# A four-layer graph network kernel: sums by destination with masks of 32 nodes as TensorE weights, turned by a second product

## The chip, the cores and the metric

The kernel runs on one core of a Trainium2 chip. The metric is the device time of one launch in microseconds (us). A core has TensorE (PE; its weight loads are PEld), VectorE (DVE), ScalarE (ACT), GpSimd (POOL) and SyncE (SP), each with its own in-order program, and 16 DMA engines. TensorE runs at 2.4 GHz or, held back, at 1.2 GHz; the profile gives the mean granted clock of a stretch as a share of 2.4.

## What is computed

Four layers pass messages over one graph of 6,250 nodes and 106,250 edges (padded to 106,624), sorted by destination; features are 256 fp32 numbers. Every layer sums, for each destination node, a message made from the row of the source node, and then does some 256x256 products and norms per node. The line that matters is the sum (layer 0; the others differ in the message):

```python
messages = edge_val[:, None] * embeddings[edge_src]
neighbor_emb = jax.ops.segment_sum(messages, edge_dst, num_segments=embeddings.shape[0])
```

Layer 1 sums the rows themselves. Layer 2 sums relu(x[src] + an edge embedding). Layer 3 splits a row into a scalar part s and three vector parts v1, v2, v3 of 64 each. With four weights tp0 to tp3 per edge and channel (from a small network) and four numbers sh0 to sh3 per edge, the message is 256 numbers: the scalar part is tp0 s sh0 + tp3 (v1 sh1 + v2 sh2 + v3 sh3), and the vector part x is tp1 s sh_x + tp2 v_x sh0.

## The kernel before

Edges are cut into tiles of 128, 17 tiles into an iteration, 49 iterations to a layer. An iteration has six groups of tiles, `GROUPS`: five of three tiles and one of two. GpSimd gathers the 128 source rows of a tile (256 fp32 each) from a table in memory by one indirect DMA per tile (L502) into `rows`. The gather of a group waits until the sum that used those rows in the iteration before is done.

The sum of a tile is a product with a mask: `hot` (L929) is 1 where an edge's destination is the window's start plus w, for w up to `WIN` = 64. The window starts at the group's first destination. For each tile `pe_sum` multiplies with the rows as weights (two halves of 128 columns) and the mask as the moving operand (L574), so the result already has features in partitions and nodes in columns, as `acc` has it; tiles of a group accumulate in PSUM, in `ps_even` and `ps_odd` by turns. VectorE adds the group's window into `acc` (`ve_add`, L955), two groups late.

In layer 3 ScalarE first makes the products v_x sh_x (`act_xp`, L1352, nine small activations a group); VectorE adds the three up and multiplies by the tp weights (`ve_u`, L996 to L1006) into `u_ring`, and makes `hot4`, the mask times sh0 to sh3 (L942). TensorE does two wide and four 64-column-wide matmuls a tile (L580 to L585); the narrow ones write the lower or the upper 64 partitions. The tp weights come from L640 and L641 (`pe_tpw`).

Every engine's order is written out by hand: for each group a loop body calls the edge work, and among it pieces of a node block of the iteration before (`PE_PARTS` and the like give the positions). In layers 2 and 3 TensorE's sum runs one group behind: the step of group k has z (layer 2, L623 to L628) or tp weights (layer 3) of this or the next group, then the sum of group k-1. In layers 0 and 1 it also runs small dummy matmuls on zeros (`pe_keep_warm`, L750) and the small network that makes the inputs of layer 3's tp weights (L600). Engines meet by semaphores that count: `summed`, `added`, `hot_ready`, `u_done`.

A flag is computed first: if the edges of any group reach beyond its window, the whole program runs another path that goes over all windows for each group.

## Time and profile before

| | us |
|---|---|
| median of 3 runs (lowest, highest) | 5413.88 (5405.11, 5414.88) |
| the profiled execution, its time | 5401.84 |
| its span, first to last instruction | 5399.8 |
| PE / PEld / DVE / ACT / POOL busy | 4819.2 / 4070.6 / 3197.4 / 2511.5 / 3296.9 |
| mean granted clock | 0.873 |

The layers follow one another: layer 0 runs from about 124 us of the span to 1203, layer 1 to 2237, layer 2 to 3806, layer 3 to 5332, the rest is setup and a last normalisation. Busy shares over the span mix these four, so they are read layer by layer. The records of a matmul are named by line and by the tile that it writes; a matmul on fp32 leaves two records, each with a weight load, one on rounded fp32 (`rounded`) leaves one. Records of TensorE overlap, since one starts while the one before drains: the time of one is best read from the start of one to the start of the next. "xN" is N records merged into one row.

### The profile page before, as it was taken

To read this page: it belongs to the slowest core of one execution; us is meant where nothing else is said; L and a number is where in the kernel's file an instruction comes from. 1 tells how busy PE (TensorE), PEld (TensorE's weight loads), DVE (VectorE), ACT (ScalarE), POOL (GpSimd) and SP (SyncE) were. 2 spreads that over 40 slices of the span, in tenths; PEclk is the share of its full clock that TensorE was granted. 3 is DMA by queue.
4 is the path that set the end of the run, shared out by engine and by line. 5 is a ranking of instruction groups with operands and counts; after the bars stand their busy time and mean duration, and the time that the engine had idled before them with its cause. 6 is when DMAs were issued, how large, how long until landed. Compare 5 with 4: busy or idle time off the path is not lost.

```text
span 5399.8 us, 123941 instructions
## 1 busy us (share of the span) xinstructions
PE 4819.2 (89%) x33687; PEld 4070.6 (75%) x33883; DVE 3197.4 (59%) x8546; ACT 2511.5 (47%) x6225; POOL 3296.9 (61%) x3343
## 2 busy tenths in 40 slices
PE   2888898889998999899999999999899999999994
PEld 1666666656666666699999999999788888888883
DVE  5344444432333233377777777777587887778776
ACT  2343443433333333366666666666454454445441
POOL 0777777767777777655555555555365665556651
PEclk7898888887888888799999999999787787779776
DMA  5444444445555555544444444444343443334442
GB/s 185 137 144 144 142 144 145 142 123 157 165 167 161 163 165 165 149 123 119 122 120 119 122 119 120 122 118 122 97 125 115 122 133 116 115 118 133 118 118 68
DMA packets 470945, 715.32 MB, mean 132 GB/s; under 512 B 154099, under 2 KB 363636, under 8 KB 470772
## 3 DMA queue, kind: packets, MB, share of 16 engines
q0 software_dynamic: 159936, 436.95, 28.4%
q1 hardware_dynamic: 185300, 142.92, 9.0%
q10 hardware_dynamic: 125664, 134.92, 7.6%
q8 instruction: 19, 0.31, 0.0%
q14 instruction: 26, 0.21, 0.0%
HBM read 598.82 MB, written 115.61 MB: 132 GB/s over the span
## 4 chain that ended last, share of the span: by engine, by line
PE 54%; issue 14%; POOL 12%; DVE 9%; DMA 7%; DVEq 3%; ACT 1%; SPq 1%; POOLq 0%; ACTq 0%
POOL rows L502 12%; PE ps_odd L574 6%; DMA rows<-table,idx 4%; PE ps_even L574 4%; PE ps_even L580 3%; PE ps_edge L600 3%; PE ps_node L518 3%; PE ps_edge L628 3%; PE ps_node L519 3%; PE ps_edge L627 3%; PE ps_edge L626 3%; PE ps_edge L640 2%; PE ps_edge L750 2%; PE ps_even L582 2%; PE ps_odd L580 2%
## 5 line engine op out<-in xcount | busy, mean ns | idle before, releaser
L502 POOL DMA_INDIRECT rows<-table,idx x3332 | 3295.3, 989 | 1910.8 <-issue 1060.7
L1352 ACT ACTIVATE arena<-rows,sh 128x64 f32<-128x64 f32 x2499 | 629.1, 335 | 654.3 <-PE ps_even L585 350.6
L574 PEld LDWEIGHTS ps_even<-hot,rows 128*128 128x128 f32 x5292 | 727.2, 211 | 131.8 <-DVE acc L955 50.0
L574 PE MATMUL ps_even<-hot,rows 128*128 128x64 f32 x5292 | 720.2, 291 | 50.1 <-DMA rows<-table,idx 25.6
L574 PEld LDWEIGHTS ps_odd<-hot,rows 128*128 128x128 f32 x4704 | 608.5, 200 | 120.3 <-issue 52.4
L574 PE MATMUL ps_odd<-hot,rows 128*128 128x64 f32 x4704 | 607.8, 279 | 37.6 <-DMA rows<-table,idx 33.8
L600 PE MATMUL ps_edge<-arena,m_sums 128*128 128x384 f32 (+1 forms) x882 | 458.8, 638 | 113.5 <-DMA arena<-in_rbf 113.2
L984 DVE SCALAR_TENSOR_TENSOR rows<-ps_edge,ew,rows 128x256 f32<-128x256 f32 x833 | 393.8, 482 | 246.6 <-PE ps_edge L628 208.4
L750 PE MATMUL ps_edge<-zeros,ident 128*128 128x512 bf16 x1568 | 495.1, 416 | 15.3 <-issue 6.4
L929 DVE TENSOR_TENSOR hot<-iota,rel 128x192 f32<-128x192 f32 (+1 forms) x1176 | 391.1, 343 | 152.3 <-PE ps_even L585 56.8
L627 PE MATMUL ps_edge<-wc_lo,split 128*128 128x256 f32 x1666 | 469.4, 282 | 0.0
L626 PE MATMUL ps_edge<-wc_hi,split 128*128 128x256 f32 x1666 | 468.6, 281 | 0.0
L628 PE MATMUL ps_edge<-wc_hi,split 128*128 128x256 f32 x1666 | 468.2, 281 | 0.0
L1325 ACT ACTIVATE arena<-ps_edge 128x384 f32<-128x384 f32 x441 | 216.7, 492 | 516.0 <-PE ps_edge L600 515.6
L1374 ACT ACTIVATE rows<-rows 128x768 f32<-128x768 f32 (+1 forms) x294 | 238.0, 809 | 368.5 <-DVE rows L984 368.5
L1368 ACT ACTIVATE split<-ps_edge,be 128x384 fp32r<-128x384 f32 (+1 forms) x590 | 330.4, 560 | 124.8 <-PE ps_edge L611 124.6
L976 DVE TENSOR_TENSOR arena<-arena 128x384 fp32r<-128x384 f32 x147 | 82.4, 561 | 509.0 <-ACT arena L1325 508.9
L750 PEld LDWEIGHTS ps_edge<-zeros,ident 128*128 128x128 bf16 x1764 | 178.8, 111 | 216.7 <-issue 130.3
L1369 ACT ACTIVATE arena<-ps_edge,be 128x384 f32<-128x384 f32 (+1 forms) x590 | 332.8, 564 | 0.0
L623 PE MATMUL ps_edge<-bc,ones 128*128 128x256 f32 x833 | 267.7, 321 | 69.0 <-DVE rows L984 67.9
L600 PEld LDWEIGHTS ps_edge<-arena,m_sums 128*128 128x128 f32 (+1 forms) x882 | 179.9, 235 | 187.6 <-issue 152.7
L627 PEld LDWEIGHTS ps_edge<-wc_lo,split 128*128 128x128 f32 x1666 | 315.7, 189 | 0.0
(212 smaller groups left out, 10473.1 us busy)
## 6 DMA issues: line engine op xcount, KB each, us to landing
r<-arena ACTq DMA_DIRECT2D x294, 192.0 KB
r_sb<-r SPq DMA_DIRECT2D x294, 192.0 KB
rows<-table,idx POOLq DMA_INDIRECT x3332
arena<-in_raw SPq DMA_DIRECT2D x496, 96.0 KB
h_t_in<-h_t ACTq DMA_DIRECT2D x196, 128.0 KB
h_t<-h_new_t ACTq DMA_DIRECT2D x147, 128.0 KB
table<-t_out ACTq DMA_DIRECT2D x98, 128.0 KB
arena<-in_rbf SPq DMA_DIRECT2D x147, 48.0 KB
```

The costliest lines, as they stand in the source:

```text
L502: pool.indirect_dma_start(rows[:, t, :], None, table[l], bass.IndirectOffsetOnAxis(ap=idx[:, t:t + 1], axis=0)).then_inc(rows_in[k], 16)
L574: mm = pe.matmul(out[:, c, :], rows[:, t, c * P:(c + 1) * P], hot[:, t, :], start=(first and c == 0), stop=last, skip_group_check=True)
L600: pe.matmul(ps_edge[:, m % 2, 0:MW], w[:, :], src, start=True, stop=True).then_inc(mlp_mm[stage], 1)
L626: pe.matmul(z, rounded(r_hi[:, k % 2, c, cols]), rounded(wc_hi[:, c, :]), start=False, stop=False)
L627: pe.matmul(z, rounded(r_hi[:, k % 2, c, cols]), rounded(wc_lo[:, c, :]), start=False, stop=False)
L628: mm = pe.matmul(z, rounded(r_lo[:, k % 2, c, cols]), rounded(wc_hi[:, c, :]), start=False, stop=(c == 1))
L750: pe.matmul(ps_edge[:, 3, :], ident[:, 0:P // 2].bitcast(BF16), zeros[:, :, :].rearrange("p c n -> p (c n)").bitcast(BF16), start=True, st ...
L929: ve.tensor_tensor(hot[:, t0:t0 + n, :], iota[:, :].unsqueeze(1).broadcast_to([P, n, WIN]), where.unsqueeze(2).broadcast_to([P, n, WIN]), ...
L984: ve.scalar_tensor_tensor(out=rows[:, t, :], in0=ps_z[:, t % 2, :], scalar=ew[:, bass.ds(i * TPI + t, 1)], in1=rows[:, t, :], op0=ALU.mult ...
L1352: ins = act.activation(u_ring[:, ring_of(k) + t - t0, 5 + x, :], rows[:, t, (1 + x) * C:(2 + x) * C], ACT.Identity, scale=sh[:, t, 1 + x:2 ...
L1368: act.activation(rounded(r_hi[:, k % 2, c, 0:n * P]), ps_edge[:, c, 0:n * P], ACT.Relu, bias=be1[:, c:c + 1])
L1369: act.activation(r_full[:, c, 0:n * P], ps_edge[:, c, 0:n * P], ACT.Relu, bias=be1[:, c:c + 1]).then_inc(r_done, 1)
```

## The change

The window is 32 nodes instead of 64. The mask becomes the weights (32 columns) and the rows the moving operand (256 columns). The three tiles of a group write three different quadrants of 32 partitions of one PSUM tile `ps_sum`, each for itself. ScalarE copies the up to 96 partitions to SBUF (`act_parts`). A second product, `pe_fold`, has these 96x128 halves as weights and `stacked`, the 32x32 identity four times one above the other, as the moving operand; it adds the tiles up and turns the result, so that `ve_add` finds features in partitions again, now 32 columns wide. The fold is issued one group later in layers 0 and 1, two later in layers 2 and 3. GpSimd makes `stacked` in the setup.

In layer 3 the products v_x sh_x on ScalarE go away. VectorE makes tp3 v_x for each x, and TensorE multiplies each with its own `hot4` mask, so the dot product is done in the accumulation. Per tile these are one matmul of 256 columns and three of 128.

```diff
-WIN = 64
+WIN = 32
...
+        ps_parts = ps_sum[:, 0, :]
+        ps_acc = ps_fold[:, :, 0:WIN]
...
-                sp.wait_ge(xp_done, (it - layer_its[3][0]) * NG + groups[-1] + 1)
-                pass_waits(sp)
...
-            if nw == 1:
-                pe.wait_ge(added, it * NG + k - 1 + NG)
+            pe.wait_ge(parts_out, (it * NG + k) * nw + w + NG * nw)
+
+            def part(j):
+                return ps_parts[j * WIN:(j + 1) * WIN, :]
+
+            if l < 3:
+                for j in range(n):
+                    mm = pe.matmul(part(j), hot[:, t0 + j, :], rows[:, t0 + j, :], start=True, stop=True, skip_group_check=True)
             else:
...
+                for j in range(n):
+                    q = ring_of(k) + j
+                    pe.matmul(part(j), hot4[:, q, 0, :], u_ring[:, q, 0:4, :], start=True, stop=False, skip_group_check=True)
+                for x in range(3):
+                    for j in range(n):
+                        q = ring_of(k) + j
+                        out = part(j).rearrange("p (b c) -> p b c", c=C)[:, 0:2 + x:1 + x, :]
+                        mm = pe.matmul(out, hot4[:, q, 1 + x, :], u_ring[:, q, 4 + x:8:3 - x, :], start=False, stop=(x == 2),
+                                       skip_group_check=True)
             mm.then_inc(summed, 1)
+
+        def pe_fold(pe, it, k, w, nw):
+
+
+            n = GROUPS[k][1]
+            g = (it * NG + k) * nw + w
+            pe.wait_ge(parts_out, g + 1 + NG * nw)
+            pe.wait_ge(added, g + NG * nw)
+            for c in range(2):
+                mm = pe.matmul(ps_acc[:, c, :], parts[0:n * WIN, k % 2, c * P:(c + 1) * P], stacked[0:n * WIN, :],
+                               start=True, stop=True, skip_group_check=True)
+            mm.then_inc(folded, 1)
...
+                if l >= 2:
+                    pe_fold_behind(pe, it, k, 2, first)
                 node(2 * k)
                 if l < 2:
                     pe_keep_warm(pe, WARM[l])
                     pe_sum(pe, l, it, k, 0, 1)
+                    pe_fold_behind(pe, it, k, 1, first)
...
-                ve.wait_ge(summed, g + 1 + NG)
+                ve.wait_ge(folded, g + 1 + NG)
...
-            ve.tensor_tensor(u[:, :, 0:8:4, :], tp[:, 0:n, 0:2, :], x[:, :, 0:1, :].broadcast_to([P, n, 2, C]), ALU.mult)
...
+            ve.tensor_tensor(u[:, :, 0:8:7, :], tp[:, 0:n, 0:2, :], x[:, :, 0:1, :].broadcast_to([P, n, 2, C]), ALU.mult)
             ve.tensor_tensor(u[:, :, 1:4, :], tp[:, 0:n, 2:3, :].broadcast_to([P, n, 3, C]), x[:, :, 1:4, :], ALU.mult)
...
-            ve.tensor_tensor(xc, tp[:, 0:n, 3, :], xc, ALU.mult).then_inc(u_done, 1)
+            ve.tensor_tensor(u[:, :, 4:7, :], tp[:, 0:n, 3:4, :].broadcast_to([P, n, 3, C]), x[:, :, 1:4, :], ALU.mult).then_inc(u_done, 1)
...
+        def act_parts(act, it, k, w, nw):
+
+
+            n = GROUPS[k][1]
+            g = (it * NG + k) * nw + w
+            act.wait_ge(summed, g + 1 + NG * nw)
+            act.wait_ge(folded, g - 1 + NG if nw == 1 else g + NG * nw)
+            act.copy(parts[0:n * WIN, k % 2, :], ps_parts[0:n * WIN, :]).then_inc(parts_out, 1)
...
                 if l == 2:
                     node(2 * k)
                     act_relu_msg(act, i, k)
+                    act_parts_behind(act, it, k, first)
                     act_x_hi(act, *ahead(i, k + 3))
                     node(2 * k + 1)
```

TensorE in layer 3, one tile before, from the program's order (`arena` holds `u_ring` and `hot4`):

```order
L580 MATMUL ps_even<-arena 128x64
L581 MATMUL ps_even<-arena 128x64
L582 MATMUL ps_even<-hot,arena 64x64
L583 MATMUL ps_even<-arena 64x64
L584 MATMUL ps_even<-arena 64x64
L585 MATMUL ps_even<-arena 64x64
```

TensorE in layer 3 now, the tp weights of a group, the fold of the group two before and the whole sum of the group before:

```order
L664 MATMUL ps_edge<-m_hi,r_sb 128x256
L665 MATMUL ps_edge<-m_lo,r_sb 128x256
L600 MATMUL ps_fold<-stacked,parts 128x32 x2
L583 MATMUL ps_sum<-arena 32x256 x3
L588 MATMUL ps_sum<-arena 32x128 x3
L588 MATMUL ps_sum<-arena 32x2x64 x6
```

Three such tiles of six matmuls are now one block of twelve, in four rounds over the quadrants, with two matmuls of the fold ahead.

VectorE in layer 3, one step before:

```order
L996 TENSOR_TENSOR arena<-arena 128x3x64
L999 TENSOR_TENSOR arena<-ps_edge,rows 128x6x64
L1002 TENSOR_TENSOR arena<-arena 128x3x64
L1003 TENSOR_TENSOR arena<-ps_edge,rows 128x3x192
L1006 TENSOR_TENSOR arena<-ps_edge,arena 128x3x64
L929 TENSOR_TENSOR hot<-iota,rel 128x192
L942 TENSOR_TENSOR arena<-hot,sh 128x768
L955 ISA
L955 TENSOR_TENSOR acc<-acc,ps_even 128x2x64
```

And one step now:

```order
L1029 TENSOR_TENSOR arena<-ps_edge,rows 128x3x2x64
L1030 TENSOR_TENSOR arena<-ps_edge,rows 128x3x192
L1031 TENSOR_TENSOR arena<-ps_edge,rows 128x3x192
L960 TENSOR_TENSOR hot<-iota,rel 128x96
L973 TENSOR_TENSOR arena<-hot,sh 128x384
L986 ISA
L986 TENSOR_TENSOR acc<-acc,ps_fold 128x2x32
```

Three products of the step have become one, the masks are half as wide, and the add reads the fold's result.

TensorE in layer 2 now, around one sum:

```order
L652 MATMUL ps_edge<-wc_hi,split 128x256
L597 REGISTER_ALU
L600 MATMUL ps_fold<-stacked,parts 128x32 x2
L570 REGISTER_ALU
L579 MATMUL ps_sum<-rows,hot 32x256 x3
L629 REGISTER_ALU
L632 ISA
L634 MATMUL ps_edge<-split,we_hi 128x384
```

Between the last product of z (L652) and the next group's first (L634) stood six matmuls of the sum; now the fold and three.

## Rows read from the trace of the kernel before

**Rows 1.** By stretch: PE, PEld, DVE, ACT, POOL busy, granted clock, DMA share, GB/s

```profile
300.00:1100.00 800.00, 717.26 (x3967) 530.12 (x4041) 342.54 (x1127) 327.94 (x525) 606.58 (x636) 0.90 0.49 143
1300.00:2100.00 800.00, 732.20 (x3719) 544.15 (x3792) 249.22 (x819) 272.23 (x485) 607.09 (x634) 0.84 0.56 163
2400.00:3600.00 1200.00, 1146.87 (x8730) 1103.72 (x8728) 899.84 (x2115) 779.82 (x1618) 653.62 (x655) 1.00 0.41 120
4000.00:5200.00 1200.00, 1134.21 (x10160) 994.72 (x10158) 958.26 (x2550) 583.66 (x2298) 722.72 (x689) 0.81 0.41 121
```

**Rows 2.** Gathers in layers 0 and 3: busy, mean ns; idle before, releasers

```profile
L502 POOL DMA_INDIRECT rows<-table,idx x636 | 607.5, 955 | 193.7 <-issue 178.8 <-DMA idx<-in_src 6.7 <-PE ps_odd L574 6.7
L502 POOL DMA_INDIRECT rows<-table,idx x689 | 722.9, 1049 | 476.7 <-PE ps_even L585 188.9 <-issue 187.9 <-PE ps_odd L585 99.8
```

**Rows 3.** Waits in layer 3 (first) and layer 2: total us, times, longest

```profile
POOL rows L502 <- PE ps_even L585: 217.1, 93, 4.0
...
PE ps_edge L623 <- DVE rows L984: 65.2, 91, 2.3
```

**Rows 4.** Two stretches of layer 3, columns as in rows 1

```profile
4600.00:4800.00 200.00, 190.54 (x1620) 166.99 (x1620) 154.02 (x406) 93.05 (x366) 113.24 (x108) 0.77 0.39 116
4800.00:5000.00 200.00, 188.42 (x1843) 165.59 (x1841) 169.33 (x455) 105.21 (x415) 129.20 (x124) 0.89 0.44 130
```

**Rows 5.** TensorE in order of time, one sum of layer 2: start us, us

```profile
2802.45 1.45 PE L574 MATMUL ps_odd<-hot,rows 128*128 128x64 f32 x12
2803.70 0.43 PE L610 MATMUL ps_edge<-split,we_hi 128*128 128x384 f32 x1
```

**Rows 6.** TensorE in order of time, fp32 matmuls of 256 columns

```profile
2813.11 0.60 PE L518 MATMUL ps_node<-w_all,q_t 128*128 128x256 f32 x2
2813.54 0.59 PE L519 MATMUL ps_node<-w_all,q_t 128*128 128x256 f32 x2
```

**Rows 7.** TensorE in order of time, one tile of layer 3

```profile
4650.44 0.43 PE L580 MATMUL ps_even<-arena 128*128 128x64 f32 x2
...
4651.03 0.27 PE L582 MATMUL ps_even<-hot,arena 128*64 128x64 f32 x1
4651.04 0.27 PE L583 MATMUL ps_even<-arena 128*64 128x64 f32 x1
...
4651.20 0.22 PE L584 MATMUL ps_even<-arena 128*64 128x64 f32 x1
...
4651.26 0.22 PE L584 MATMUL ps_even<-arena 128*64 128x64 f32 x1
...
4651.41 0.43 PE L580 MATMUL ps_even<-arena 128*128 128x64 f32 x2
```

**Rows 8.** TensorE in order of time, tp weights of two groups of layer 3

```profile
4655.03 0.39 PE L640 MATMUL ps_edge<-m_hi,r_sb 128*128 128x256 f32 x1
...
4656.44 0.28 PE L641 MATMUL ps_edge<-m_lo,r_sb 128*128 128x256 f32 x1
```

**Rows 9.** VectorE in order of time, one step of layer 3

```profile
4876.42 0.34 DVE L929 TENSOR_TENSOR hot<-iota,rel 128x192 f32<-128x192 f32 x1
4876.80 0.96 DVE L942 TENSOR_TENSOR arena<-hot,sh 128x768 f32<-128x768 f32 x1
...
4877.87 0.35 DVE L996 TENSOR_TENSOR arena<-arena 128x192 f32<-128x192 f32 x1
4878.14 0.55 DVE L999 TENSOR_TENSOR arena<-ps_edge,rows 128x384 f32<-128x384 f32 x1
...
4878.88 0.75 DVE L1003 TENSOR_TENSOR arena<-ps_edge,rows 128x576 f32<-128x576 f32 x1
4879.54 0.34 DVE L1006 TENSOR_TENSOR arena<-ps_edge,arena 128x192 f32<-128x192 f32 x1
4879.81 0.35 DVE L929 TENSOR_TENSOR hot<-iota,rel 128x192 f32<-128x192 f32 x1
```

**Rows 10.** ScalarE's copy out of PSUM in layer 3, 128x256: busy, mean ns

```profile
L1403 ACT COPY y_t<-ps_tp 128x256 f32<-128x256 f32 x47 | 16.4, 349 | 0.0
```

114 lines of the change are left out of this document (52 added, 62 removed).

## The prediction

> **What bounds the kernel now.** I read the busy time by stretch first, one stretch inside each layer [rows 1]. A gather count per stretch turns into a time per iteration, since every iteration has 17 gathers: layer 0 800 us x 17/636 = 21.4 us, layer 1 21.5 us (634 gathers), layer 2 1200 x 17/655 = 31.1 us, layer 3 1200 x 17/689 = 29.6 us; each layer has 49 iterations. Two limits show. In layers 0 and 1 it is GpSimd's issue of the gathers: one takes 0.955 us and 0.30 us pass to the next [rows 2], 17 x 1.255 = 21.3 us, which is the whole iteration. There TensorE, 0.90 busy, could be quicker without effect. In layers 2 and 3 TensorE is busy for 0.95 of the time, and GpSimd waits for TensorE's sums (217 us in layer 3) [rows 3]. In layer 3 the granted clock is 0.81, and the rate follows it: 108 gathers in 200 us at 0.77, 124 at 0.89 [rows 4]. So only TensorE's work in layers 2 and 3 can bring time, until the gathers are the bound there too. In layer 3 a gather takes 1.049 us, so that floor is 17 x 1.35 = 22.9 us.
>
> **Sums of layers 0 to 2.** Before, a group of three tiles is 6 fp32 matmuls of 64 columns with 128 columns of weights, each with two records: 12 records, 2802.45 to 2803.70, 1.25 us at full clock [rows 5], about 0.104 us a record. That is the loading of weights more than the 64 columns. Now a tile is one matmul of 256 columns with the 32-column mask as weights. A 256-column fp32 matmul takes 0.43 us at full clock (2813.11 to 2813.54 is two records of one; the next follows at once) [rows 6]. If the three tiles of a group run side by side, a group is 0.43 us. Evidence that they can: layer 3 already pairs 64-column weights in two halves of the array, L582 and L583 start 0.01 us apart, though in program order one stands behind the other, and the next pair follows after 0.06 us, 4651.20 to 4651.26 [rows 7]. By the 0.43 us of [rows 6] a record of 64 fp32 columns needs 0.054, so a pair one after the other would need 0.107. Three at once is not in the trace; bounds are 0.43 (all three) and 1.28 us (one after another). I take 0.43, as two streams of different data show no slowing.
>
> Going to narrow tiles and back costs something: a tile of layer 3 takes 0.97 us (4650.44 to 4651.41), its 4 wide records are 4 x 0.104 and its four pairs of narrow ones 4 x 0.06 (4651.20 to 4651.26), together 0.66; about 0.32 is left for the two changes [rows 7]. Now this comes once a group. The fold adds two fp32 matmuls of 32 columns with 128-column weights, 4 records at 0.104 = 0.42 us. Sum: 0.43 + 0.32 + 0.42 = 1.17 us, for the two-tile group too, where 8 records took 0.83. Per iteration 6 x 1.17 = 7.0 against 5 x 1.25 + 0.83 = 7.1: **nothing gained or lost** in layers 0 to 2 on TensorE. Bounds for layer 2: changes of mode at nothing, -1.9 us an iteration, which I hold for unlikely; one after another, a group is 1.28 + 0.74 = 2.02 and the two-tile one 1.6 us, +4.6.
>
> **Sums of layer 3.** Before: 17 x 0.97 = 16.5 us at full clock. Now 12 matmuls a group in four rounds over the quadrants: one round of 256 columns, 0.43, three of 128 columns, 0.21 each, so 1.07 us, plus 0.32 and 0.42: 1.81 us a group, 10.9 us an iteration. That saves **5.6 us at full clock**. The rest of TensorE's work there is 34 records of L640/L641 at 0.118 (4655.03 to 4656.44 is 12 steps, the first with a refill) [rows 8] = 4.0 us, and the node block's 2.4: four fp32 matmuls of 256 columns at 0.43 and six of 128 or less at some 0.11. Before 22.9 us; divided by 0.81 that is 28.3, and the busy row has 1134/1200 x 29.6 = 28.0, so the account closes. Now 17.3 us. The clock after is not known. Layers 0 and 1, which run at the gathers' pace with TensorE partly waiting, have 0.90 and 0.84 [rows 1]; I take 0.87: 19.9 us, under the floor of 22.9.
>
> **VectorE in layer 3.** From the hot mask at 4876.42 to the next at 4879.81 a step is 3.39 us [rows 9]. Removed are three operations on 192 columns (the two sums L996 and L1002 and the product L1006; L996 to L999 is 0.27 start to start). Added is one product of 576 columns, 0.66 like L1003 to L1006. The product with sh (L942) has 384 columns for 768: 0.96 becomes about 0.55, which L999 takes for 384. The hot mask and the add have half their columns, an estimated 0.1 less each. Per step -0.81 + 0.66 - 0.41 - 0.15 = -0.7 us, 2.7 us; over 17/3 steps 4 us less, so busy 23.6 us an iteration (958/1200 x 29.6) goes to some 19.5. **ScalarE** loses its 51 small activations an iteration (L1352), most of 584/1200 x 29.6 = 14.4 us, and gets six copies of at most 96x256 out of PSUM, 0.35 us as L1403 [rows 10], 2.1 us. It is no limit there. The same copies are new in layers 0 to 2: ScalarE has 20.2 of 31.1 us busy in layer 2, so 22.3 now.
>
> **The new waits.** The fold needs the copy, and the copy needs the sum. TensorE folds group k-2 (k-1 in layers 0 and 1) after it has done other work, z of a whole group in layer 2 (21 records like those of [rows 8], 2.5 us), so the copy, 0.35 us and two handovers, is over. Behind the copy on ScalarE stand the rounding of the raw attributes two groups ahead and the first ReLUs; they come up to 0.4 us later and have the time of a step of 5 us. VectorE's add now waits for the fold, which in layer 2 stands right behind z and ends before the message step of the last tile does. A sum waits for the copy of the group before, as ps_sum is single. I cost all these at nothing in layer 2, at +0.5 us an iteration (+25 us) where they are not covered. VectorE gets 1 us lighter there, which may return some of TensorE's 65 us of waits for it [rows 3]. The mask's width of 32 nodes suits: 384 edges at 17 a node span 23 nodes, and the widest group of these inputs has 27.
>
> **What is late next in layer 3.** The gathers' floor is 22.9 us, TensorE has 19.9 and VectorE 19.5 of it, both in program order. Layers 2 and 3 today leave TensorE (1200 - 1147)/1200 x 31.1 = 1.4 and by the same sum 1.6 us an iteration of idle time [rows 1]. I add 1.1 us: **24.0 us** instead of 29.6, 5.6 x 49 = -274 us. Of SyncE's queue only a wait goes: the sh load no longer waits for ScalarE's products. GpSimd's three small adds in the setup lie beside the loads. The sh load of a second half now comes just in time behind the gathers; that is in the 1.1. Closing folds add 1 to 2 us a layer, +6. Layers 0, 1, 2, setup and final: 0.
>
> **Sum.** The profiled execution has 5401.8 us around a span of 5399.8; 5401.8 - 274 + 6 = 5134. The median of the runs is 12 us over the profiled one, so about **5145 us**.
>
> **Rivals.**
> *Layer 3 falls short of the gathers' pace.* The clock stays at the lowest of [rows 4], 0.77, TensorE needs 17.3/0.77 = 22.5 us, and of the chain sum, copy, fold, add some 0.65 us a group is uncovered (the copy's 0.35 and two handovers of about 0.15): 22.5 + 3.9 = 26.4 us, -157 us instead of -274: 5262. For: three engines within a tenth or so of one pace, all in program order. Against: TensorE does other work between sum and fold, and the layers with more idle time have 0.84 and 0.90.
> *The quadrants hinder each other.* Three streams take 1.5 times one: layer 2 +0.21 x 6 x 49 = +63, layer 3 TensorE (17.3 + 3.2)/0.87 = 23.6 and waits, 25.2 us, +59: 5267. For: no row has three streams; against: the pairs. The Trainium skill, page TensorE: Matmul & The Clock Gate, Part 3, gives 2.38 times for three 32-column tiles at 512 columns, not 3; by that page a round would stretch by 1.26, an estimate of +33 us in layer 2 while layer 3 keeps the gathers' pace, 5178. No row here shows three tiles.
> *The quadrants run one after another: slower.* Layer 2 +4.6 us an iteration (+227). Layer 3: 17 x 1.07 + 6 x 0.74 + 6.4 = 29.0 us of work, with 1.6 of waits 30.6 us at full clock and 33.8 at 0.9 (+49 to +206). Layers 0 and 1 have 19.2 x 0.90 = 17.2 and 19.7 x 0.84 = 16.5 us of work at full clock; with 4.6 more 21.8 and 21.1, which at 0.9 to 1.0 is +20 to +230. Together 5414 + 296 to + 663: 5710 to 6080, say 5880. The point from which the whole is slower than before: a round that takes 1.9 times a single one (126 us per unit in layer 2, 360 per unit in layer 3 from 1.4 on, against 274).
> *The change does not do what it says.* If one group spanned over 32 nodes the program would run the all-windows path, many times slower; the inputs exclude it.
>
> **Chances.** Forecast 0.56; short of pace 0.20; hindering 0.13; one after another 0.08; within noise for reasons not seen 0.03. Low end: layer 3 at its floor 22.9 (-328) and 1 us an iteration from layer 2 (-49), 5414 - 377 + 6 = 5043. High end: short of pace, the uncovered 25 us and hindering of about half of 1.5 in layer 2, 5262 + 25 + 50, 5340. Faster 0.88, same 0.03, slower 0.09, where 0.2% (11 us) is about what the measurement tells apart.
>
> **What would show it.** In the profile after: the records of the layer 0 to 2 sum (L579) for the three tiles starting 0.01 us apart (right) or 0.2 us apart (wrong); from the first of L579 to the next full-width matmul 0.75 us at full clock; the fold (L600) 0.42; layer 3 with over 800 gathers in 1200 us and GpSimd's idle time put to issue, not to ps_sum; layer 2 at 655 gathers in 1200 us give or take 15; layers 0 and 1 unchanged at 635 in 800 us. It would be wrong if waits on parts or ps_fold stood among TensorE's or VectorE's longest, or if layer 2 went by more than 2 us an iteration either way.

## The result and the profile after

| | before | after |
|---|---|---|
| median of the runs beside each other, us | 5409.49 | 5209.41 (5207.88 to 5212.39) |
| ratio, 95% interval | | 0.9634 (0.9615 to 0.9652) |
| span of the profiled execution | 5399.8 | 5209.1 |
| mean granted clock | 0.873 | 0.877 |

The kernel is 3.7% faster. The range, 5040 to 5340 us, held the time; the forecast of 5145 lay 64 us too low. By stretch, columns as in [rows 1]; the last stretch is another one than there, because layer 3 now ends near 5100:

```profile
300.00:1100.00 800.00, 726.27 (x3658) 345.83 (x3657) 296.81 (x1118) 398.77 (x744) 607.47 (x633) 0.85 0.50 143
1300.00:2100.00 800.00, 734.72 (x3426) 365.45 (x3426) 222.48 (x819) 346.81 (x708) 606.53 (x636) 0.82 0.57 164
2400.00:3600.00 1200.00, 1083.69 (x7874) 894.73 (x7873) 813.75 (x1995) 793.54 (x1742) 585.52 (x618) 1.00 0.39 113
3950.00:4950.00 1000.00, 850.92 (x8680) 667.82 (x8681) 817.28 (x2114) 156.02 (x493) 706.56 (x721) 0.87 0.52 151
```

Layers 0 and 1 still make 633 and 636 gathers in 800 us. Layer 2 made 655 in 1200 us before and makes 618 now: it is **slower**. Layer 3 makes 721 in 1000 us, where the kernel before made 573 in the same stretch. For exact figures I took the starts of the gathers from each trace, first gather of the third iteration to first gather of the 48th, over 45. All runs below are told in these numbers:

| us an iteration | layer 0 | layer 1 | layer 2 | layer 3 | median, us |
|---|---|---|---|---|---|
| before | 21.44 | 21.47 | 31.13 | 29.45 | 5409 |
| after | 21.51 | 21.44 | 32.97 | 23.73 | 5209 |
| forecast | 21.4 | 21.5 | 31.1 | 24.0 | 5145 |

Layer 3 gave 5.72 x 49 = 280 us and layer 2 took 1.84 x 49 = 90 us back. That is the whole difference: -280 + 90 is -190, and the spans differ by 191.

TensorE in order of time, after, around a sum of layer 2 and one of layer 3 (xN: N records in one row):

```profile
2801.01 0.53 PE L600 MATMUL ps_fold<-stacked,parts 96*128 96x32 f32 x4
2801.47 0.63 PE L579 MATMUL ps_sum<-rows,hot 128*32 128x256 f32 x6
2802.03 0.44 PE L634 MATMUL ps_edge<-split,we_hi 128*128 128x384 f32 x1
...
4507.00 0.63 PE L583 MATMUL ps_sum<-arena 128*32 128x256 f32 x6
4507.45 0.83 PE L588 MATMUL ps_sum<-arena 128*32 128x128 f32 x18
4508.22 0.38 PE L664 MATMUL ps_edge<-m_hi,r_sb 128*128 128x256 f32 x1
...
4509.02 0.53 PE L600 MATMUL ps_fold<-stacked,parts 96*128 96x32 f32 x4
4509.39 0.68 PE L525 MATMUL ps_node<-w_all,h_t_in 128*128 128x256 f32 x2
```

The layer 2 sum takes 0.56 us from its start to the next product, the fold 0.46. Together they are 1.02 us instead of the 1.25 of [rows 5], a little better than the 1.17 forecast. In layer 3 the sum is 4507.00 to 4508.22 = 1.22 us (forecast 1.39) and the fold 0.37. So TensorE's work did not make layer 2 slower: it is busy there for 1083.69 of 1200 us where it was busy for 1146.87, and by iteration that is about 29.8 us both before and after. It waits, 3.2 us an iteration instead of 1.4. From the longest waits of layer 2, after, 2400 to 3600 us (engine, line, what it waited for; us in total, times, longest):

```profile
POOL rows L509 <- PE ps_sum L579: 473.0, 210, 4.6
...
DVE split L994 <- ACT split L1365: 160.8, 181, 1.7
...
PEld ps_edge L647 <- DVE rows L1015: 143.7, 146, 1.6
PE ps_edge L647 <- DVE rows L1015: 115.3, 109, 1.4
...
ACT parts L1374 <- PE ps_sum L579: 51.8, 76, 0.8
```

The same stretch of the kernel before:

```profile
PE ps_edge L623 <- DVE rows L984: 52.8, 76, 1.1
DVE split L963 <- ACT split L1340: 50.3, 153, 0.7
```

VectorE waits three times as long for ScalarE's rounding of the raw attributes (L1365, `act_x_hi`), and TensorE twice as long for VectorE's messages. The timeline of one such place, after, ScalarE and VectorE beside TensorE's sum:

```profile
2812.24 0.84 ACT L1394 ACTIVATE rows<-rows 128x768 f32<-128x768 f32 x1 [2.18 <-DVE rows L1015]
...
2812.47 0.59 PE L526 MATMUL ps_node<-w_all,q_t 128*128 128x256 f32 x2
...
2812.99 0.63 PE L579 MATMUL ps_sum<-rows,hot 128*32 128x256 f32 x6
...
2813.68 0.37 ACT L1374 COPY parts<-ps_sum 96x256 f32<-96x256 f32 x1 [0.59 <-PE ps_sum L579]
...
2813.95 0.51 ACT L1365 CAST split<-arena 128x384 fp32r<-128x384 f32 x1
...
2814.49 0.56 DVE L994 TENSOR_TENSOR split<-arena,split 64x384 fp32r<-64x384 f32 x1 [1.69 <-ACT split L1365]
```

ScalarE is done with the ReLU near 13.1, stands 0.59 us until TensorE's sum is there (TensorE had the node block's products, L525 and L526, ahead of it), copies, and only then rounds. VectorE's L994 (`ve_x_lo`, the rest that the rounding left off) waits for the rounding, 1.69 us, and behind L994 stand the addition and the next group's messages.

### The profile page after: what moved, and what is told of

It is laid out like the page before. It is cut to its first block, busy times and chain, and to the rows that moved or that the text cites. A ratio compares the mean times of both kernels' runs of the same rounds, so it can differ in the third digit from the quotient of the medians.

```text
span 5209.1 us, 117164 instructions
## 1 busy us (share of the span) xinstructions
PE 4451.0 (85%) x30257; PEld 2963.8 (57%) x30257; DVE 2859.2 (55%) x7958; ACT 2260.2 (43%) x4902; POOL 3210.4 (62%) x3346
## 4 chain that ended last, share of the span: by engine, by line
PE 44%; issue 16%; POOL 10%; DVE 10%; DMA 10%; ACT 4%; DVEq 3%; SPq 1%; ACTq 1%; POOLq 0%
POOL rows L509 10%; DMA rows<-table,idx 5%; PE ps_fold L600 5%; PE ps_sum L579 5%; PE ps_edge L624 4%; PE ps_edge L778 3%; PE ps_edge L652 3%; PE ps_edge L651 3%; PE ps_edge L650 3%; PE ps_edge L647 2%; PE ps_node L525 2%; PE ps_sum L588 2%; DMA arena<-in_rbf 2%; PE ps_node L526 2%; PE ps_sum L583 2%
## 5 line engine op out<-in xcount | busy, mean ns | idle before, releaser
L509 POOL DMA_INDIRECT rows<-table,idx x3332 | 3208.1, 963 | 1813.9 <-issue 1016.2
L1374 ACT COPY parts<-ps_sum 96x256 f32<-96x256 f32 (+1 forms) x1176 | 427.8, 364 | 1797.0 <-PE ps_sum L588 983.0
L600 PEld LDWEIGHTS ps_fold<-stacked,parts 96*128 96x128 f32 (+1 forms) x4704 | 674.6, 206 | 461.8 <-issue 378.5
L600 PE MATMUL ps_fold<-stacked,parts 96*128 96x32 f32 (+1 forms) x4704 | 755.5, 285 | 140.7 <-DVE acc L986 117.1
L986 DVE TENSOR_TENSOR acc<-acc,ps_fold 128x64 f32 x1176 | 260.1, 221 | 829.4 <-PE ps_fold L600 752.9
L579 PE MATMUL ps_sum<-rows,hot 128*32 128x256 f32 x4998 | 613.2, 428 | 44.7 <-DMA rows<-table,idx 44.2
L778 PE MATMUL ps_edge<-zeros,ident 128*128 128x512 bf16 x1764 | 570.4, 439 | 0.0
L652 PE MATMUL ps_edge<-wc_hi,split 128*128 128x256 f32 x1666 | 468.3, 281 | 0.0
L579 PEld LDWEIGHTS ps_sum<-rows,hot 128*32 128x32 f32 x4998 | 138.3, 113 | 415.2 <-issue 385.4
L960 DVE TENSOR_TENSOR hot<-iota,rel 128x96 f32<-128x96 f32 (+1 forms) x1176 | 290.5, 252 | 65.7 <-issue 45.7
L650 PEld LDWEIGHTS ps_edge<-wc_hi,split 128*128 128x128 f32 x1666 | 315.6, 189 | 0.0
```

The source lines that it names most:

```text
L509: pool.indirect_dma_start(rows[:, t, :], None, table[l], bass.IndirectOffsetOnAxis(ap=idx[:, t:t + 1], axis=0)).then_inc(rows_in[k], 16)
L579: mm = pe.matmul(part(j), hot[:, t0 + j, :], rows[:, t0 + j, :], start=True, stop=True, skip_group_check=True)
L600: mm = pe.matmul(ps_acc[:, c, :], parts[0:n * WIN, k % 2, c * P:(c + 1) * P], stacked[0:n * WIN, :], start=True, stop=True, skip_group_che ...
L650: pe.matmul(z, rounded(r_hi[:, k % 2, c, cols]), rounded(wc_hi[:, c, :]), start=False, stop=False)
L652: mm = pe.matmul(z, rounded(r_lo[:, k % 2, c, cols]), rounded(wc_hi[:, c, :]), start=False, stop=(c == 1))
L778: pe.matmul(ps_edge[:, 3, :], ident[:, 0:P // 2].bitcast(BF16), zeros[:, :, :].rearrange("p c n -> p (c n)").bitcast(BF16), start=True, st ...
```

## The experiments

**Theory.** Layer 2 lost its 1.84 us by ScalarE's order: the copy, with its wait for TensorE's sum, stands ahead of the rounding, and the rounding feeds VectorE at once. **Rival:** copy, fold and the changes of the array's form cost by their own work, wherever they stand. A second question is where layer 3's gain comes from (the masks as weights, the narrower window, or the dot product's move), and a third is what bounds layer 3 now.

**Rounding first.** In layer 2:

```diff
                     act_relu_msg(act, i, k)
-                    act_parts_behind(act, it, k, first)
                     act_x_hi(act, *ahead(i, k + 3))
+                    act_parts_behind(act, it, k, first)
                     node(2 * k + 1)
```

> One edit to the changed kernel: in layer 2 ScalarE does the rounding of the raw attributes (x_hi of group k+3) ahead of its copy of the three partial sums, not behind it. Theory A (order): layer 2 went from 31.2 to 33.1 us an iteration because the copy waits for TensorE's sum, which stands behind the node blocks' matmuls, and the rounding, VectorE's x_lo and all that stands behind x_lo on VectorE wait with it. Then layer 2 comes back to 30.5 to 31.2 us, the wait of VectorE's x_lo falls from 186 us towards the 63 us of before, and the time is 5209 - 49 x 2.2 = about 5100 us (5085 to 5125). Theory B (work): the fold's two matmuls, the copy and the two changes of the array's form cost TensorE and ScalarE what layer 2 lost, wherever they stand. Then the time stays within 15 us of 5209. Theory C (new wait): the copy, now later, makes TensorE's fold or next sum wait instead; the sum is two groups from its fold, so at most some 0.4 us of a group's 5.5 us is uncovered: 5209 to 5260 us.

Measured: 5127.38 us, ratio to the kernel before 0.9485 (0.9464 to 0.9506). Layer 2 takes 31.23 us an iteration, the others are as they were (21.48, 21.42, 23.77). One row by stretch of this run, and the waits in 2400 to 3600 us:

```profile
2400.00:3600.00 1200.00, 1133.62 (x8315) 941.12 (x8313) 870.56 (x2111) 840.95 (x1841) 633.41 (x652) 1.00 0.41 120
```

```profile
PE ps_edge L647 <- DVE rows L1015: 65.2, 77, 1.0
DVE split L994 <- ACT split L1365: 48.3, 114, 0.7
...
ACT parts L1374 <- PE ps_sum L579: 22.6, 76, 0.4
```

Two lines in another order are worth 82 us. Both waits are back near those of before. The time lies 2 us above theory A's range and far from B's and C's: the rounding's place was the fault, and TensorE's waits in this stretch show no new one for the copy.

**The copy twice.** The opposite dose, in layer 2, with the rounding where the change put it:

```diff
+            if twice:
+                act.copy(spare_copy[0:n * WIN, :], ps_parts[0:n * WIN, :])
             act.copy(parts[0:n * WIN, k % 2, :], ps_parts[0:n * WIN, :]).then_inc(parts_out, 1)
```

> One edit to the changed kernel: in layer 2 ScalarE copies the partial sums twice in each group, first into a tile that nobody reads, which puts some 0.35 us more behind the wait for TensorE's sum and ahead of the rounding of x_hi. Theory A (order): all that stands behind the copy comes later by that much in most groups, up to 6 x 0.35 = 2.1 us an iteration, 49 iterations: 5209 + 50 to 100 = 5260 to 5310 us. Theory B (the work of TensorE is what was lost): ScalarE has some 11 of 33 us free in an iteration of layer 2, so the second copy fits in and the time stays at 5205 to 5225 us.

Measured: 5284.59 us, ratio 0.9775 (0.9753 to 0.9797), 75 us over the changed kernel. Layer 2 takes 34.45 us, 1.48 more, 0.25 a group for a copy of 0.36; ScalarE is busy for 811 of 1200 us there and had room by the share. In this run's waits of the same stretch the chain lengthened link by link:

```profile
DVE split L995 <- ACT split L1366: 205.2, 174, 3.1
...
PE ps_edge L648 <- DVE rows L1016: 140.6, 104, 1.7
```

Theory A holds at both doses, B (the work alone) fails at both.

**The change in layer 3 alone.** Layers 0 to 2 sum as before, with windows of 32; no copy, no fold there:

```diff
+            if l < 3:
+                pe.wait_ge(added, it * NG + k - 1 + NG if nw == 1 else (it * NG + k) * nw + w + NG * nw)
+                out = ps_old(k)
+                for t in range(t0, t0 + n):
+                    first, last = t == t0, t == t0 + n - 1
+                    for c in range(2):
+                        mm = pe.matmul(out[:, c, :], rows[:, t, c * P:(c + 1) * P], hot[:, t, :],
+                                       start=(first and c == 0), stop=last, skip_group_check=True)
+                mm.then_inc(summed, 1)
+                return
...
-                    act_parts_behind(act, it, k, first)
                     act_x_hi(act, *ahead(i, k + 3))
```

> The change in layer 3 alone: windows are 32 columns everywhere, but layers 0 to 2 sum as the kernel before does (rows as weights, the mask's 32 columns passed, no copy by ScalarE, no fold). Theory A (order of ScalarE in layer 2): without the copy layer 2 is back at its 31.2 us an iteration or a little under, layer 3 stays at 23.9: 5209 - 49 x 1.9 = about 5116 us (5090 to 5130). Rival (the narrow window or the pace of transfers slowed layer 2, not copy and fold): layer 2 stays at 33.1 and the time at 5195 to 5220 us.

Measured: **5100.46 us**, ratio 0.9433 (0.9411 to 0.9454). Layer 2 takes 30.75 us, layer 3 23.77. So layers 0 to 2 are better off without the turned sum, though it takes less of TensorE (1.02 us a group; in this run 12 records of 32 columns take 1.26): layer 2 is 0.48 us an iteration quicker than with the rounding first, and layers 0 and 1 sit at the gathers' pace either way (21.49, 21.44). With windows of 32 the old sum gives 30.75 us, so what the change put on top in layer 2 is 2.22 us, not 1.84: 1.74 by the place of the rounding and 0.48 that copy and fold cost even with the rounding first. The narrow window hid 0.38 of it.

**The narrow window alone.** The kernel before with `WIN = 32` (and the sizes of two buffers that follow from it):

```diff
-WIN = 64
+WIN = 32
```

> The kernel before with its windows at 32 columns instead of 64 and nothing else of the change: rows stay the loaded side of the array, no quadrants, no fold, layer 3's dot product on ScalarE. Theory A (loading bounds): in layers 2 and 3 each product of the sum costs its load of 128 columns twice, some 0.21 us, whatever the 64 or 32 columns passed, so TensorE's sums stay as long; VectorE's masks get cheaper, which no layer waits for much. The time is 5370 to 5415 us, layer 3 at 29.0 to 29.7 us an iteration. Rival (columns bound): the sums shrink with the columns, layer 3's six products a tile from 2.8 to some 1.6 us a group; then layer 3 falls to about 24 us and most of the gain needs no quadrants: 5100 to 5200 us.

Measured: 5437.03 us, ratio 1.0065 (1.0039 to 1.009), 0.65% slower. Layer 2 gains a little (30.74 us, as in the run above), and layer 3 **loses**, 30.57 us. A tile of layer 3 in order of time and the row by stretch:

```profile
4650.80 0.41 PE L580 MATMUL ps_even<-arena 128*128 128x32 f32 x2
...
4651.72 0.41 PE L580 MATMUL ps_even<-arena 128*128 128x32 f32 x2
```

```profile
3950.00:4950.00 1000.00, 993.81 (x8186) 919.38 (x8185) 670.31 (x2046) 470.35 (x1853) 535.95 (x553) 0.68 0.40 116
```

At full clock a tile costs 0.92 us against 0.97 in [rows 7]: half the columns save next to nothing, as the forecast assumed. That it is the loading of weights which costs instead is the reading left, not something that this run shows by itself. But the granted clock of the stretch is 0.68, where the kernel before had 0.81 in the same stretch, and TensorE does not pause (994 of 1000 us busy). The rival (columns bound) is refuted. My expectation missed the sign: it had no term for the clock, and the rows show no other thing that got worse.

**One quadrant for all.** In layers 0 to 2 the three tiles of a group are multiplied into the same quadrant (two partial sums of three are left out; one more matmul in the setup fills the quadrants that no tile writes):

```diff
-                    mm = pe.matmul(part(j), hot[:, t0 + j, :], rows[:, t0 + j, :], start=True, stop=True, skip_group_check=True)
+                    mm = pe.matmul(part(0), hot[:, t0 + j, :], rows[:, t0 + j, :], start=True, stop=True, skip_group_check=True)
```

> The changed kernel with the three tiles of a group in layers 0 to 2 all multiplied into the first quadrant's 32 partitions instead of three quadrants (the other two partial sums are left out, so the output is not the reference's); layer 3 as it is. The instructions are the same in number and size, only their place in the array differs. Theory A (quadrants run side by side): the six records of a sum, 0.56 us in the changed kernel's trace, now run one after another, 3 x 0.43 and the change of form, about 1.4 us; layer 2, bound by TensorE, gets up to 6 x 0.85 = 5 us an iteration longer, 36 to 38 us, and layers 0 and 1 some of it too: 5400 to 5750 us. Rival (the short time of the sum has nothing to do with quadrants, 32 loaded columns are simply cheap): the sum stays at 0.56 us and the time within 20 us of 5209.

Measured: 5420.54 us, ratio 1.0042 (1.0029 to 1.0055), 211 us over the changed kernel. Layer 2 takes 37.43 us, layers 0 and 1 21.53 and 21.39. The sum in order of time, and layer 0 by stretch:

```profile
2804.65 1.48 PE L580 MATMUL ps_sum<-rows,hot 128*32 128x256 f32 x6
2806.06 0.44 PE L635 MATMUL ps_edge<-split,we_hi 128*128 128x384 f32 x1
```

```profile
300.00:1100.00 800.00, 784.28 (x3571) 400.57 (x3644) 292.90 (x1113) 397.66 (x741) 607.48 (x632) 1.00 0.51 143
```

The same six records take 1.41 us instead of 0.56. The difference, 0.85, is two rounds of the 0.43 of [rows 6]: with each tile in a quadrant of its own, three cost about what one costs. What is over, 1.41 - 3 x 0.43 = 0.12 us, is an estimate of the price of both changes of form; it takes the 0.43 of full-width weights for a 32-column tile as well. The edit moves the place in the array and the partitions written together, so it can't tell which of the two makes the tiles wait for each other. The Trainium skill, page TensorE: Matmul & The Clock Gate, Part 3, gives 2.38 times for three 32-column tiles at 512 columns. As a whole, form included, the ratio here is 1.41/0.56 = 2.5, close to it; with 0.12 us taken off both it is 2.9, so the missing part lies in the form and not in the rounds, if the form costs the same in both runs. Layer 2 pays 4.46 us an iteration of the 4.7 added (five groups with two rounds more, one with one). Layers 0 and 1 pay nothing, and in layer 0 the granted clock went from 0.85 to 1.00 while TensorE was busy for 784 us of 800 instead of 726.

**The dot product back on ScalarE.** Quadrants and fold everywhere, but layer 3's products by ScalarE and VectorE as before, and TensorE multiplies 256 and four times 64 columns. Its part of the edit (ScalarE's and VectorE's instructions are those of the kernel before):

```diff
-                for x in range(3):
+                for x in range(4):
                     for j in range(n):
                         q = ring_of(k) + j
-                        out = part(j).rearrange("p (b c) -> p b c", c=C)[:, 0:2 + x:1 + x, :]
-                        mm = pe.matmul(out, hot4[:, q, 1 + x, :], u_ring[:, q, 4 + x:8:3 - x, :], start=False, stop=(x == 2),
-                                       skip_group_check=True)
+                        s = hot4[:, q, x, :] if x else hot[:, t0 + j, :]
+                        out = part(j)[:, x * C:(x + 1) * C]
+                        mm = pe.matmul(out, s, u_ring[:, q, 4 if x else 5, :], start=False, stop=(x == 3),
+                                       skip_group_check=True)
```

> The change without its second half: 32-column masks as weights in three quadrants and the fold in all layers, but layer 3's dot product stays with ScalarE's nine products a group and VectorE's five instructions, as in the kernel before; TensorE multiplies 256 and four times 64 columns a tile instead of 256 and three times 128. Theory A (layer 3's gain is TensorE's, by the masks as weights): the sum costs TensorE no more than the 1.22 us of the changed kernel, layer 3 runs at 24 to 25 us an iteration, and the move of the dot product adds little: 5205 to 5260 us. Theory B (the move is needed too): ScalarE's nine products stand in the same queue as its copy of the partial sums, and VectorE keeps its 3.1 us or more a group; layer 3 lies at 26 to 28 us: 5310 to 5420 us.

Measured: 5236.6 us, ratio 0.97 (0.9675 to 0.9725): 27 us over the changed kernel by the medians, 32 by the iterations (layer 3 at 24.39 us). Of layer 3's 5.72 us an iteration 5.06 come with windows of 32 and the masks as weights (the window alone cost 1.12), 0.66 with the dot product's move. ScalarE is busy for 652 of 1000 us there and its copy still comes in time: the fold waits 21.5 us for it in 1000, 19.1 in the changed kernel. Theory A.

**What bounds layer 3 now.** Four edits on the kernel with the change in layer 3 alone (5100 us), the first and the fourth each with a second on top. Its trace has this once an iteration; TensorE in order of time, then VectorE, and the row by stretch:

```profile
4203.27 0.28 PE L678 MATMUL ps_edge<-m_lo,r_sb 128*128 128x256 f32 x1
4205.40 0.63 PE L613 MATMUL ps_fold<-stacked,parts 64*128 64x32 f32 x4 [1.85 <-DVE acc L1007]
...
4208.42 0.58 PE L677 MATMUL ps_edge<-m_hi,r_sb 128*128 128x256 f32 x1 [0.60 <-DVE arena L1052]
4208.81 0.42 PE L678 MATMUL ps_edge<-m_lo,r_sb 128*128 128x256 f32 x1
4209.02 0.41 PE L677 MATMUL ps_edge<-m_hi,r_sb 128*128 128x256 f32 x1
```

```profile
4203.57 0.56 DVE L988 TENSOR_TENSOR arena<-hot,sh 128x384 f32<-128x384 f32 x1
4205.12 0.22 DVE L1007 TENSOR_TENSOR acc<-acc,ps_fold 128x64 f32 x1 [1.00 <-issue]
```

```profile
3950.00:4950.00 1000.00, 852.83 (x8720) 666.09 (x8714) 820.35 (x2138) 159.12 (x504) 689.00 (x711) 0.88 0.52 150
```

TensorE stands 1.85 us at the fold, since `ps_fold` is single and VectorE's addition of the group ahead stands behind `load_starts`, 1.00 us of "issue". After it and a second pause of 0.60 TensorE's records step by 0.21 us, not 0.12: the lower of the two levels, 1.2 and 2.4 GHz.

First, the fold behind the sum:

```diff
-                if l == 3:
-                    pe_fold_behind(pe, it, k, 2, first)
                 node(2 * k)
...
                     pe_sum(pe, l, it - 1, NG - 1, 0, 1)
+                if l == 3:
+                    pe_fold_behind(pe, it, k, 2, first)
```

> The kernel with the change in layer 3 alone (5100 us), and one more edit: in layer 3 TensorE does a step's sum before the fold of the group ahead of it, not behind it. In its trace TensorE waits once an iteration about 1.85 us in front of the fold for VectorE's addition, which stands behind a load of the window starts (1.0 us), and its next products run at the lower clock (0.41 us a record instead of 0.28). Theory A (this wait is on the path): the sum fills the wait, layer 3 goes from 23.8 to about 22 us an iteration, 5100 - 49 x 1.5 = 5025 us (5000 to 5060). Theory B (VectorE, 2.6 us a group and 82% busy, and the gathers' 21.4 us set the pace): TensorE only waits elsewhere, 5085 to 5110 us.

Measured: 5253.44 us, ratio 0.9734 (0.9707 to 0.9762), **slower by 153**; layer 3 at 26.86 us. Both theories miss. The wait changed sides; the row by stretch and waits of this run, 3950 to 4950 us:

```profile
3950.00:4950.00 1000.00, 833.05 (x7652) 642.95 (x7650) 715.63 (x1875) 139.41 (x442) 597.95 (x625) 0.82 0.46 132
```

```profile
DVE acc L1007 <- PE ps_fold L613: 199.2, 73, 3.4
...
PE ps_edge L677 <- DVE arena L1052: 125.3, 73, 2.4
...
PEld ps_fold L613 <- DVE acc L1007: 33.8, 37, 1.0
```

Now VectorE waits for the fold, its products come late, and TensorE waits for these. These waits are the smaller part of the 3.09 us an iteration: over the same 45 iterations as in the table TensorE's idle time rises by 0.97 us (3.54 to 4.51) and its busy time by 2.13 (20.22 to 22.35), with the same instructions at a granted clock of 0.82 instead of 0.88. On top of this run, the load of the starts moved behind the last addition of the iteration before:

```diff
                 if k == 0 and l == 3:
-                    starts = load_starts(ve, i, NG)
+                    starts = load_starts(ve, i, NG) if first else loaded_starts(ve, NG)
...
                     ve_add(ve, l, it, k - LAG, 0, 1, starts[k])
+                if l == 3 and k == NG - 1:
+                    fetch_starts(ve, i + 1, NG)
```

> The kernel of the run before (fold behind the sum in layer 3), and in layer 3 VectorE loads the window starts of the next iteration at the end of the last group instead of ahead of its first addition. Theory A (VectorE's 1 us in front of the addition is what makes everything in the first group late): 10 to 40 us less than the run before. Theory B (VectorE waits for nothing else at the end of the iteration either, the load costs its 1 us wherever it stands): within 8 us of the run before.

Measured: 5233.14 us (5216.62 to 5252.57), ratio 0.9685 (0.9652 to 0.9718); layer 3 at 26.93 in the profiled run. 20 us less by the medians, but the runs spread over 36 us and the trace, which is that of the slowest of them (5252.57), shows no shorter iteration: unclear between A and B. Its row by stretch:

```profile
3950.00:4950.00 1000.00, 888.61 (x7623) 677.81 (x7622) 716.92 (x1878) 138.46 (x439) 595.32 (x626) 0.75 0.46 131
```

The edit did take pauses away, 4.51 to 3.02 us an iteration of TensorE's idle time, and the granted clock fell from 0.82 to 0.75: busy time rose from 22.35 to 23.91 us and took all of it back.

Second, the fold moved the other way:

```diff
+                if l == 3:
+                    pe_fold_behind(pe, it, k, 2, first)
                 if l == 3 and k == 0:
                     pe_tpw(pe, i, 0)
                 elif l == 3 and k + 1 < NG:
                     pe_tpw(pe, i, k + 1)
-                if l == 3:
-                    pe_fold_behind(pe, it, k, 2, first)
```

> The kernel with the change in layer 3 alone (5100 us), with layer 3's fold moved the other way: ahead of the step's products of tpw instead of behind them, some 1.4 us earlier in TensorE's queue. Theory A (VectorE's addition waits for the fold, 56 us in 73 waits of 1000 us, and that wait is on the path): layer 3 gets up to 1 us an iteration shorter, 5055 to 5095 us. Theory B (TensorE then waits for VectorE's addition of the group before, in front of tpw instead of behind it, and VectorE's products come later): layer 3 gets 1 to 3 us longer, 5150 to 5250 us.

Measured: 5254.76 us, ratio 0.9719 (0.9703 to 0.9736), layer 3 at 26.91. Theory B, a little above its price: the wait of TensorE's fold for the addition rises from 78 to 112 us of 1000, and that for ScalarE's copy from 26 to 107 (waits, same stretch):

```profile
PE ps_fold L613 <- DVE acc L1007: 112.0, 49, 2.9
PE ps_fold L613 <- ACT parts L1395: 107.2, 171, 0.6
```

Third, VectorE's weighted masks on ScalarE, ahead of its copy:

```diff
+        def act_hot4(act, i, it, k):
...
+            for t in range(t0, t0 + n):
+                for x in range(4):
+                    ins = act.activation(hot4[:, ring_of(k) + t - t0, x, :], hot[:, t, :], ACT.Identity, scale=sh[:, t, x:x + 1])
+            ins.then_inc(hot_ready, 1)
```

> The kernel with the change in layer 3 alone (5100 us), and one more edit: in layer 3 the weighted masks (the mask times each of the four harmonics, 0.56 us of VectorE's 2.6 a group) are made by ScalarE, twelve small products a group of some 0.2 us, placed ahead of its copy of the partial sums; ScalarE is 16% busy there. Putting the fold behind the sum made this layer 3 us an iteration longer because VectorE's addition then waited for the fold, which speaks for VectorE as what sets layer 3's pace. Theory A (VectorE is on the path): layer 3 goes from 23.8 to 21.8 to 23 us an iteration, 5000 to 5065 us. Theory B (ScalarE's queue, now 2.8 us a group with a wait for TensorE's sum in it, becomes late, or TensorE's products and its clock set the pace): 5085 to 5180 us.

Measured: 5097.78 us, ratio 0.9431 (0.9416 to 0.9447), no change; layer 3 at 23.70. VectorE's busy time fell from 820 to 705 of 1000 us and nothing came of it: its amount of work was not the bound, theory A is refuted. ScalarE, busy for 762 us instead of 159, did not become the bound in its place, as the last run below goes faster with the same load on it.

Fourth, the load of the starts moved as above, with the fold left where the change has it:

> The kernel with the change in layer 3 alone (5100 us), fold where it was, and in layer 3 VectorE loads the next iteration's window starts behind its last addition instead of ahead of its first. In that kernel TensorE stands 1.85 us once an iteration in front of the fold, since the addition it waits for stands behind this load of 1.0 us. Theory A (that wait is on the path, and the fold may only not be moved): TensorE waits 0.9 us less, layer 3 goes from 23.8 to about 22.9 us an iteration, 5100 - 45 = 5055 us (5040 to 5080). Theory B (the 1.0 us is paid at the other place as well, because something else is then late by as much): 5090 to 5110 us.

Measured: **5022.83 us**, ratio 0.9289 (0.9274 to 0.9305), 78 us less; layer 3 at 22.21 us. TensorE in order of time at the place, and the row by stretch:

```profile
4223.40 0.63 PE L613 MATMUL ps_fold<-stacked,parts 64*128 64x32 f32 x4 [0.83 <-DVE acc L1007]
...
4226.38 0.39 PE L677 MATMUL ps_edge<-m_hi,r_sb 128*128 128x256 f32 x1 [1.14 <-DVE arena L1052]
4226.60 0.28 PE L678 MATMUL ps_edge<-m_lo,r_sb 128*128 128x256 f32 x1
4226.72 0.28 PE L677 MATMUL ps_edge<-m_hi,r_sb 128*128 128x256 f32 x1
```

```profile
3950.00:4950.00 1000.00, 856.69 (x9200) 660.97 (x9198) 861.18 (x2274) 170.24 (x540) 736.23 (x740) 0.95 0.53 156
```

The wait went from 1.85 to 0.83 us, and an iteration from 23.77 to 22.21, half as much again as the 1.02 taken away. Theory A, but the time lies 17 us under its range. The pause is not where most of it came from: the next one, for VectorE's products, grew from 0.60 to 1.14 us, and in all TensorE's idle time fell by 0.51 us an iteration (3.54 to 3.03). Its busy time fell by 1.04 (20.22 to 19.18): behind the pauses the records now step by 0.12 us instead of 0.21, and the granted clock of the stretch is 0.95 instead of 0.88. The same edit behind the moved fold took three times as much idle time away, and there the clock fell. So what the edit is worth hung on the clock, which went one way here and the other there; why is open, and no run changed the clock alone. At 22.21 us layer 3 is also nearly at the gathers' pace: one takes 0.995 us here, and 17 x 1.295 = 22.0.

Both last edits together:

> The run before and the weighted masks on ScalarE together (which alone gave 5098 us). VectorE then has 70% of its time in use in layer 3 and no load ahead of its first addition. Theory A (each of the two hid behind the other): layer 3 at 22 to 22.8 us an iteration, 5010 to 5050 us. Theory B (TensorE's own work, 0.85 of the time at a granted clock of 0.87, and the gathers set the pace of the rest): no more than the run before gives by itself, 5050 to 5105 us.

Measured: **5012.82 us**, ratio 0.9265 (0.925 to 0.9281). Layer 3 takes 22.01 us; its median iteration is 21.6 and the gathers' issue is 17 x 1.255 = 21.3. The time is at the low end of theory A's range, but most of it the run before had given already; beside that run the masks' move brings 10 us, where alone it brought 3. It may have hid behind the wait, or it may act through the gathers, which take 0.950 us here instead of 0.995 and so lower their floor by 0.8 us; the runs do not tell these apart. This is the fastest kernel of the study, 197 us ahead of the change as given. Its times overlap with none of the run before it.

## Why the prediction was right in the sum, and where it was not

*Bounds of each layer*: right. Layers 0 and 1 did not move, with TensorE's sums at 1.25 us, at 1.02 and even at 1.9 (one quadrant and the fold).

*Quadrants side by side at 0.43 us*: right, shown by 1.41 against 0.56 us. At the rival's 1.5 times one the sum would be 1.5 x 0.43 + 0.12 = 0.77 us. At the 1.26 worked out from the Trainium skill, page TensorE: Matmul & The Clock Gate, Part 3, it would be an estimated 0.66. One after another would have cost layer 2 the 4.46 us measured (I had 4.6).

*Two changes of form at 0.32 us*: too dear. They cost some 0.12. The remainder of the tile in [rows 7] held something else, which stays open; with 32 columns the tile still takes 0.92 us. *The fold at 0.42*: right, 0.46 and 0.37.

*Layer 3 at 24.0 us*: 23.73 measured, but partly by luck, as errors cancel. TensorE's sum and fold are 1.59 us a group, not 1.81, and the clock 0.87 is as assumed: (17.3 - 6 x 0.22)/0.87 is 18.4 us, not 19.9. But TensorE is busy for 20.2 us an iteration (851 of 1000 us x 23.73), so this account leaves 1.8 us open, and the forecast's 19.9 was close to the whole for reasons that it did not have. VectorE's step is right: 4507.35 to 4510.04 in the trace after is 2.69 us, forecast 2.7. The gathers' floor was wrong: I held a gather at the 1.049 us of [rows 2], and it takes 0.981 now, so 21.8 is the floor. The time above the floor is 1.9 us, where I had added 1.1, so a floor 1.1 too high hid 0.8 of waits. The waits include the link of `ps_fold`, addition and starts, which the prediction does not name for layer 3: its sign of being wrong, "if waits on parts or ps_fold stood among TensorE's or VectorE's longest", came true. Gathers and that wait after, 3950 to 4950 us:

```profile
L509 POOL DMA_INDIRECT rows<-table,idx x721 | 707.6, 981 | 293.7 <-issue 187.7 <-PE ps_sum L588 104.9 <-DMA idx<-in_src 1.2
```

```profile
PE ps_fold L600 <- DVE acc L986: 78.0, 43, 2.0
```

That this link decides much of the pace, in itself and by the clock that came with it, is shown by the two runs that moved only the load of the starts or only the masks: -78 us and -3.

*Layer 2 at nothing*: **this is the step that failed**, in "The new waits". I wrote that the rounding of the raw attributes comes "up to 0.4 us later" and has "the time of a step of 5 us", and gave +0.5 us an iteration as the price if it were uncovered. Two things were wrong. The delay is not the copy's 0.35 us alone but the copy plus its wait for a sum that stands behind the node block's products on TensorE, 0.59 us of waiting in the place shown and 51.8 us in 76 places over 1200. And the rounded attributes are for group k+3, which TensorE reads much later, but VectorE's `ve_x_lo` takes them in the same step k, in program order ahead of the addition and the next messages; so there was never a step of time. The term was 1.84 us an iteration, +90 us, of which 82 go by two lines in another order. It is also near the bound that I had set for being wrong, 2 us an iteration, and the 618 gathers lie outside the 655 give or take 15 that I had named. The forecast corrected for it, 5145 + 90 - 13 (layer 3 at 23.73) = 5222, less the 12 us by which I had set the median over the profiled execution (here 5210.9 for the profiled one and 5209.4 for the median), is 5210.

*Dot product on TensorE*: I gave no separate price; it is worth 0.66 us an iteration of layer 3, about 30 us.

## What to carry to other kernels

When an instruction that waits is put into an engine's queue, cost it by what stands behind it and by when the consumers of that reach it in their own program order, not by which group the data is for. Put such a copy behind whatever the other engines need next: that was worth 82 us here. A register load moved off the path of a single buffer gave 78 in one kernel, and nothing clear in another where the fold stood elsewhere, so such a price is good for its own order only. A busy share does not say which engine sets the pace: taking 12 points of load off VectorE gave 3 us, taking 1 us of loading from in front of one addition gave 78. Compare TensorE's idle and busy time by iteration before a gain is put down to a pause. And a form that is cheaper on one engine need not be used everywhere: in layer 2 the older sum, 0.24 us a group dearer on TensorE, gives the quicker kernel, and layers 0 and 1 do not care.

## What the runs showed of the hardware that I had not expected

- The granted clock did not simply follow TensorE's busy share. With 32 instead of 64 columns passed per matmul, TensorE busy for 994 of 1000 us, layer 3's clock fell from 0.81 to 0.68. With one quadrant, layer 0's rose from 0.85 to 1.00 as TensorE was busy for 784 instead of 726 of 800 us. One and the same edit, which takes pauses away, raised the clock of layer 3 from 0.88 to 0.95 with the fold in its place and lowered it from 0.82 to 0.75 with the fold behind the sum. So a saving on TensorE was taken back by its clock twice here and added to once; why is open.
- Three tiles of 32 weight columns and 256 fp32 columns each, in three quadrants, take 0.56 us with the change to this form and back, and 1.41 us in one quadrant. By the 0.43 us of one matmul that is one round against three, and 0.12 us for the form (an estimate).
- Position in a queue is sharp: TensorE's fold earlier or later within its step of layer 3 costs 3.1 us an iteration in both directions (26.91 and 26.86 against 23.77), earlier as idle time (3.54 to 5.94 us), later mostly as busy time at a lower clock.
- A mean gather in layer 3 takes 1.049 us before, 0.981 after, 0.950 in the kernel with VectorE's masks on ScalarE and 0.957 in the one with the fold behind the sum; why is open, no run was made for it.
